# Row tiles in groups of three, expert rounds in halves, and a turn moved behind the scores

### Which function is being tuned?

```
h = einsum('bhid,oi,od->bho', x, weighted_sum, weight)
h = h + attention(layernorm(h))        # 16 heads of 16, each query sees 13 neighbours, softmax, projection
xn2 = layernorm(h)
grouped = xn2.reshape(B, 16, 32, 256)                       # groups of 32 positions
logits  = einsum('bgtd,des->bgtes', grouped, controller)    # 128 experts
perm    = (logits + tie == max over t of it)                # each expert picks one position per group
dispatched = einsum('bgtd,bgtes->bgesd', grouped, perm)
inner      = relu(einsum('bgesd,desf->bgesf', dispatched, f1) + bias)      # 32 wide
inter      = einsum('bgesf,esfd->bgesd', inner, f2)
out        = h + einsum('bgesd,bgtes->bgtd', inter, perm)
```

### What was edited?

The turn of batch 2's normalised rows goes from before batch 3's scores to after them, and from banks 0 and 1 to banks 2 and 3; its two high parts go between batch 3's exponentials on ScalarE and its two low parts between the row sums and the attention rows on VectorE. The row tiles from the ninth on are picked in groups of three, which go round seven banks (batch and half change inside a group). The second expansion is cut in halves around the first contraction, and each later expansion goes between the two halves of the contraction before it. Job numbers and the shares of ScalarE and VectorE in the copies follow.

```diff
-        L01 += 1
-        PERM_TURN = L01 - 2
-        L2 -= 1
+        PERM_TURN = L01 - 1
+        L3 += 1
+        XN2_TURN = (L2 - 1, L3 - 1)
...
-        ROW_BANKS = ((4, 5, 6, 7), (4, 5, 6, 7), (0, 1, 4, 5), (6, 7, 3, 0), (1, 4, 5, 6), (7, 3, 0, 1), (4, 5, 6, 2), (7, 3, 0, 1))
+        CYCLE = (0, 1, 4, 5, 6, 7, 3)
+        ROW_BANKS = ((4, 5, 6, 7), (4, 5, 6, 7), *(tuple(CYCLE[(4 * i + c) % 7] for c in range(4)) for i in range(6)))
...
-                turn_xn2(b, after(PREP, ja + 3 if b < 2 else L01 - 1))
+                if b < 2:
+                    turn_xn2(b, after(PREP, ja + 3))
                 scores(b + 1, jw + 2, (0, 1))
...
             scores(3, LW - 1, (3,))
...
+            pe.wait_ge(xn2_ready, 12)
+            for i in range(2):
+                turn4(2 + i, XN2_TURN[i], [xn2[:, t, i * P:(i + 1) * P] for t in range(8, 12)])
+
+            def dispatch(first, count):
+
+                units = [(u // 4, u % 4) for u in range(first, first + count)]
+                for b in sorted({i // 2 for i, c in units}):
+                    pe.wait_ge(xn2_ready, 4 * (b + 1))
+                    if b < 2:
+                        pe.wait_ge(copied[b], PREP[b] + PERM_TURN + 1)
+                    else:
+                        k, job = (PERM2, PERM3)[b - 2]
+                        pe.wait_ge(copied[k], job + 1)
+                for i, c in units:
                     room(*row_tile(i, c))
                 for t in range(TILES):
-                    for c in range(4):
-                        k, rows = row_tile(i, c)[0], slice(32 * c, 32 * c + 32)
+                    for i, c in units:
+                        b, half, k, rows = i // 2, i % 2, row_tile(i, c)[0], slice(32 * c, 32 * c + 32)
                         last = nc.tensor.matmul(bank[k][:, t * P:(t + 1) * P], xn2[rows, 4 * b + t, half * P:(half + 1) * P],
...
-            dispatch(0)
-            route(2, after(PREP, L01), *ROUTE2)
+            dispatch(0, 4)
+            route(2, after(XN2_TURN, 1), *ROUTE2)
             turn_xn2(3, XN_TURN)
-            dispatch(1)
-            route(3, after(XN_TURN, 1), *ROUTE3)
+            dispatch(4, 4)
+            route(0, after(XN_TURN, 1), *ROUTE3)
             turn_perms(2, *PERM2)
-            dispatch(2)
-            dispatch(3)
-            dispatch(4)
+            for first in (8, 11, 14):
+                dispatch(first, 3)
             turn_perms(3, *PERM3)
-            dispatch(5)
-            dispatch(6)
-            dispatch(7)
+            for first in (17, 20, 23, 26, 29):
+                dispatch(first, 3)
...
+                order = [(q, k) for k in range(2) for q in range(ROUND)] if rnd == 0 else [(q, k) for q in range(ROUND) for k in range(2)]
+                if part is not None:
+                    order = order[ROUND * part:ROUND * (part + 1)]
...
             expand(0)
-            expand(1)
-            for rnd in range(4):
+            expand(1, 0)
+            contract(0, 0)
+            expand(1, 1)
+            contract(1, 0)
+            for rnd in range(1, 4):
                 contract(0, rnd)
+                if rnd < 3:
+                    expand(rnd + 1)
                 contract(1, rnd)
-                if rnd < 2:
-                    expand(rnd + 2)
...
             last_probs(1)
+            high(2, XN2_TURN[0], xnT_high[:, 0, :], late_high)
             exps(3, 3)
             last_evens(0)
+            high(3, XN2_TURN[1], xnT_high[:, 1, :], late_high)
...
             for t in range(3):
                 row_sums(3, t)
+            late_low(0)
             last_odds(0)
             row_sums(3, 3)
             last_odds(1)
+            late_low(1)
...
             even_experts(0)
-            even_experts(1)
             for n in range(16):
                 take_contracted(dve, nc.vector.tensor_copy, n, 1)
-                if n in (3, 7):
-                    even_experts(n // 4 + 2)
+                if n in (1, 5, 9):
+                    even_experts(n // 4 + 1)
```

More of the change, by code:

```diff
@@ L201, in build @@
         early2_added, early2_rstd, stat2_done, aggr2_done, eps2_added, rstd2_ready = (sem(n) for n in ("early2_added", "early2_rstd", "stat2_done", "aggr2_done", "eps2_added", "rstd2_ready"))
-        xn2_ready = sem("xn2_ready")
+        xn2_ready, late_high = sem("xn2_ready"), sem("late_high")
         tied, gmax_done = sem("tied"), sem("gmax_done")
@@ L527, in out_proj, with route @@
                 last.then_inc(filled[k], 1)
-            def route(b, jobs, k, job):
+            def route(turned, jobs, k, job):
                 for i in range(2):
-                    pe.wait_ge(copied[i], jobs[i])
+                    pe.wait_ge(copied[turned + i], jobs[i])
                 room(k, job)
@@ L629, in _ @@
                     value_rows(t, j2 + 6, j3 + 6)
-                turn_xn2(b, after(PREP, ja + 3 if b < 2 else L01 - 1))
+                if b < 2:
+                    turn_xn2(b, after(PREP, ja + 3))
                 scores(b + 1, jw + 2, (0, 1))
                 if b < 2:
-                    route(b, after(PREP, ja + 4), 2, j2 + 8)
+                    route(0, after(PREP, ja + 4), 2, j2 + 8)
                 scores(b + 1, jw + 2, (2,))
             scores(3, LW - 1, (3,))
[L637 to L645, removed]
-                for c in range(4):
+            pe.wait_ge(xn2_ready, 12)
[11 more added lines that the diff above has]
+                for i, c in units:
                     room(*row_tile(i, c))
                 for t in range(TILES):
-                    for c in range(4):
-                        k, rows = row_tile(i, c)[0], slice(32 * c, 32 * c + 32)
+                    for i, c in units:
+                        b, half, k, rows = i // 2, i % 2, row_tile(i, c)[0], slice(32 * c, 32 * c + 32)
                         last = nc.tensor.matmul(bank[k][:, t * P:(t + 1) * P], xn2[rows, 4 * b + t, half * P:(half + 1) * P],
@@ L691, in all_dispatched, with expand @@
                             pe.wait_ge(copied[k], job + 1)
-            def expand(rnd):
+            def expand(rnd, part=None):
                 s = rnd % 2
                 pe.wait_ge(f1_loaded[rnd], 32)
+                order = [(q, k) for k in range(2) for q in range(ROUND)] if rnd == 0 else [(q, k) for q in range(ROUND) for k in range(2)]
+                if part is not None:
+                    order = order[ROUND * part:ROUND * (part + 1)]
                 if rnd == 0:
@@ L698, in expand @@
                 room(4 + s, ROW_END[4 + s] + rnd // 2)
-                for q, k in [(q, k) for k in range(2) for q in range(ROUND)] if rnd == 0 else [(q, k) for q in range(ROUND) for k in range(2)]:
+                for q, k in order:
                     if rnd == 0 and (q, k) == (0, 1):
@@ L708, in expand @@
                                                 stop=((q, k) == (ROUND - 1, 1)) if rnd == 0 else (k == 1), tile_position=(0, 32 * j))
-                last.then_inc(filled[4 + s], 1)
+                if part != 0:
+                    last.then_inc(filled[4 + s], 1)
             def contract(half, rnd):
@@ L958, in _ @@
                 queries(1, jw + 1)
-                take_xn(ja + 3 if b < 2 else L01 - 1)
+                if b < 2:
+                    take_xn(ja + 3)
             act.wait_ge(v_written[0], 16 * BATCH)
@@ L986, in _ @@
             keep_perms(2, *PERM2)
-            take_dispatched(act, nc.scalar.copy, 2, (0, 1, 2))
-            take_dispatched(act, nc.scalar.copy, 3, (0, 1, 3))
+            take_dispatched(act, nc.scalar.copy, 2, (0, 1, 3))
+            take_dispatched(act, nc.scalar.copy, 3, (0, 2, 3))
+            keep_perms(3, *PERM3)
             take_dispatched(act, nc.scalar.copy, 4, (1, 3))
-            keep_perms(3, *PERM3)
-            take_dispatched(act, nc.scalar.copy, 5, (0, 2))
-            take_dispatched(act, nc.scalar.copy, 6, (1, 3))
+            take_dispatched(act, nc.scalar.copy, 5, (1, 3))
+            take_dispatched(act, nc.scalar.copy, 6, (0, 1, 3))
             take_dispatched(act, nc.scalar.copy, 7, (1, 3))
@@ L1001, in _ @@
             odd_experts(0)
-            odd_experts(1)
             for n in range(16):
                 take_contracted(act, nc.scalar.copy, n, 0)
-                if n in (3, 7):
-                    odd_experts(n // 4 + 2)
+                if n in (1, 5, 9):
+                    odd_experts(n // 4 + 1)
             with act.Fori(0, NT // 2) as i2:
@@ L1241, in _ @@
                 value_rows(3, j2 + 6, j3 + 6)
-                take_xn(n + 5)
+                if b < 2:
+                    take_xn(n + 5)
                 row_maxima(b + 1, 0, jw + 2)
@@ L1257, in last_odds, with late_low @@
                     in1=even[:, t % 2, :].rearrange("p (n d) -> p n d", d=HD), op0=ALU.mult, op1=ALU.add).then_inc(copied[k], 1)
+            def late_low(i):
+                dve.wait_ge(late_high, i + 1)
```

(11 more changed lines are left out.)

### Where does the old version spend its time?

The page is one execution under the profiler, slowest core; times in us unless marked ns, Lnnn a source line. Parts: engine busy times, 40 slices in busy tenths (PEclk is TensorE's granted clock), DMA queues, the critical chain, the costliest instruction groups (busy, mean ns, idle before and its releaser), DMA issues.

```text
span 254.6 us, 8017 instructions
## 1 busy us (share of the span) xinstructions
PE 236.4 (93%) x3352; PEld 206.0 (81%) x3352; DVE 174.0 (68%) x395; ACT 120.7 (47%) x237; POOL 58.1 (23%) x66
## 2 busy tenths in 40 slices
PE   7899889999999999999999999979876979889995
PEld 7899679998888998888799889858665879876662
DVE  3646725787857777966788785797975366666773
ACT  5553644355451455634245546174576244553331
POOL 8802401223611112540113361153200000000000
PEclk9999999999999999999999999999999799999999
DMA  6933968830049822015900595754996000002222
GB/s 200 355 49 90 314 186 155 233 130 3 0 102 186 198 100 82 4 23 153 158 1 3 214 399 138 170 80 109 215 214 129 5 3 5 3 3 82 85 82 86
DMA packets 36153, 30.20 MB, mean 119 GB/s; under 512 B 21542, under 2 KB 32022, under 8 KB 36118
## 3 DMA queue, kind: packets, MB, share of 16 engines
q1 hardware_dynamic: 32822, 28.90, 44.4%
q10 hardware_dynamic: 3296, 0.79, 1.6%
HBM read 23.28 MB, written 4.35 MB: 109 GB/s over the span
## 4 chain that ended last, share of the span: by engine, by line
PE 73%; SPq 9%; DVE 6%; DMA 4%; issue 4%; ACT 1%; POOL 0%; DVEq 0%
PE bank L386 23%; PE bank L376 19%; PE bank L723 6%; SPq L321 5%; PE bank L485 5%; PE bank L467 4%; PE bank L704 4%; PE bank L752 4%; DMA f_bias_sb<-L_ffn_bias 4%; PE bank L651 3%; PE bank L499 2%; SPq L274 1%; PE bank L521 1%; PE bank L526 1%; PE bank L523 1%
## 5 line engine op out<-in xcount | busy, mean ns | idle before, releaser
L1371 POOL TENSOR_TENSOR score<-score,row_max 128x512 f32<-128x512 f32 x16 | 16.8, 1049 | 70.7 <-DVE row_max L1073 70.7
L1019 DVE TENSOR_TENSOR xT_low<-bank,xT_high 128x512 fp32r<-128x512 f32 x32 | 20.6, 686 | 17.2 <-ACT xT_high L794 17.0
L794 ACT CAST xT_high<-bank 128x512 fp32r<-128x512 f32 x32 | 17.4, 595 | 18.7 <-PE bank L376 18.7
L815 ACT COPY h<-bank 128x256 f32<-128x256 f32 x16 | 6.0, 373 | 25.0 <-DVE stat L1029 25.0
L376 PE MATMUL bank<-ident,x_sb 128*128 128x128 f32 x128 | 17.0, 275 | 0.5 <-ACT f_biasT L790 0.4
L1330 DVE COPY mixed<-bank 128x512 f32<-128x512 f32 x16 | 11.1, 692 | 8.4 <-PE bank L376 8.4
L790 ACT COPY mixed<-bank 128x512 f32<-128x512 f32 x16 | 9.4, 586 | 15.4 <-PE bank L376 15.4
L376 PE MATMUL bank<-ident,interT_a 128*128 128x128 f32 x64 | 15.6, 285 | 0.9 <-DVE interT_b L772 0.9
L467 PE MATMUL bank<-k_bd,q_eo 128*32 128x128 f32 x512 | 15.6, 274 | 0.0
L376 PEld LDWEIGHTS bank<-ident,x_sb 128*128 128x128 f32 x128 | 14.1, 141 | 1.8 <-issue 1.6
L723 PE MATMUL bank<-inner_bd,f_sb 64*128 64x128 f32 x256 | 15.1, 274 | 0.0
(11 more groups left out here) (159 smaller groups left out, 591.7 us busy)
## 6 DMA issues: line engine op xcount, KB each, us to landing
x_sb<-x SPq DMA_DIRECT2D x16, 512.0 KB, 5.7
f_sb<-L_ffn_f SPq DMA_DIRECT2D x32, 128.0 KB, 4.4
v_bd<-v_scratch SPq DMA_DIRECT2D x16, 136.0 KB, 4.3
v_scratch<-v_sb SPq DMA_DIRECT2D x8, 256.0 KB, 2.2
f_early<-L_ffn_f SPq DMA_DIRECT2D x4, 512.0 KB, 5.4
out<-y_sb SPq DMA_DIRECT2D x16, 128.0 KB, 1.7
k_bd<-kT SPq DMA_DIRECT2D x14, 128.0 KB, 2.6
v_bd<-v_scratch SPq DMA_DIRECT2D x14, 120.0 KB, 3.1
```

The costliest lines, as they stand in the source:

```text
L794: nc.scalar.copy(dst, bank[i][:, :]).then_inc(high_done[i] if done is None else done, 1)
L1019: nc.vector.tensor_tensor(dst, bank[i][:, :], high_part.bitcast(F32), ALU.subtract).then_inc(copied[i], 1)
L1371: nc.gpsimd.tensor_tensor(rows, rows, row_max[:, t, :].unsqueeze(2).broadcast_to([P, 16, KEYS]), ALU.subtract).then_inc(shifted, 1)
```

### How fast was the old version?

| | |
|---|---|
| median of 3 runs | 256.36 us (255.34 to 257.71) |
| profiled execution | 256.52 us, its span 254.6 us |
| TensorE matmul busy | 236.4 us (93%) |
| VectorE busy | 174.0 us (68%) |
| ScalarE busy | 120.7 us (47%) |
| GpSimd busy | 58.1 us (23%) |
| mean granted TensorE clock | 0.993 of full speed |

### What happened to the run time?

New time over old: 1.0041, so close to no change.

The changed kernel takes 257.62 us (median of 20 runs, 256.36 to 258.56), the kernel before 256.42 us (20 runs, 255.34 to 258.2). The ratio is 1.0041, 95% interval 1.0025 to 1.0057: the change costs about 1.05 us (0.0041 x 256.4), where 1.6 us of gain was forecast.

What follows compares the result with a forecast made beforehand. TensorE, busy 93% of the span, was taken to bound the kernel wherever the change acts. Gains of 0.2, 0.5 and 0.9 us summed to 1.6 us off 256.4: 254.8 us, 8 times in 10 between 252.6 and 256.8.

Steps and rivals of the forecast that it cites:

- Row tiles in threes: Row-tile groups: seven banks remove most of 1.5 and 0.8 us waits for copies, eight groups replace six; 0.5 us gain.
- The prediction's objection: Row tiles: a group of four takes 1.17 us, three should hardly be shorter, and eight groups replace six.
- The prediction's slow case: Groups of three cost 1.17 us each, no wait saved, expansion idle stays: about 259 us; slower by over 1%: 0.07.
- Scores first: Batch 3's scores to exponentials start about 1 us earlier, second value product stays near 170.2 us; 0.2 us gain.
- Halves: Expert rounds: contractions between half expansions break up 2.5 us of "issue" idle, first contraction waits about 0.8 us; 0.9 us gain.

### Why was the prediction wrong?

The main cause of the loss is a bank. In the new cycle the last of the 32 row tiles falls on bank 4, and the first expansion fills bank 4, so TensorE stands until ScalarE has copied that last tile: 1.15 us in the trace of the changed kernel, with no such wait before. From the end of the row tiles to the second stretch of the expansions the changed kernel takes 4.73 us, and 3.53 us with that wait gone. Exchanging banks 4 and 6 in the cycle and nothing else brought the ratio to the kernel before from 1.0041 (1.0025 to 1.0057) to 0.9993 (0.9970 to 1.0017), 1.2 us; giving the last tile bank 4 in the kernel before brought that one to 1.0054 (1.0026 to 1.0081).

- *Row tiles in threes: most of 2.3 us of waits removed, two groups added, 0.5 us gained.* This is the step that failed. The waits between groups did fall, to 0.7 us, but the prediction looked only at how one group waits for another. It never followed the new bank table past its end, to the step that takes a bank over after the last group: the first expansion, and so it put the 1.15 us at nothing. Apart from that wait the 0.5 us did not come either. The prediction's objection was right: a group of three is hardly shorter than one of four (four groups of three in a row took 4.12 us, 1.03 us each; two of four in a row 2.09 us, 1.05 us each), and TensorE's work on these row tiles grew from 7.37 to 8.86 us, 1.5 us, about as much as the 1.6 us that the waits gave back. With the banks exchanged, groups of three are not told apart from groups of four (0.9993 and 1.0013 of the kernel before, the rest of the change being in both). The prediction's slow case, 259 us, held the length of a group for the danger; the loss came from elsewhere.
- *Scores first: lead of about 1 us, 0.2 us booked.* The mechanism was right. The probabilities came 1.47 us earlier (164.78 against 166.25 us) and the second value product did not (170.49 against 170.22 us). With the turn moved behind the scores and nothing else changed the ratio was 1.0013 (0.9984 to 1.0041). That the wait is for the spread of the values into v_bd is read from the trace, where the product begins 0.09 us after the last piece lands (170.40 us); no run took that transfer away.
- *Halves: 2.5 us of "issue" broken up, 0.9 us booked.* The size was wrong, and it came out at nothing: with the expert rounds in halves and nothing else changed the ratio was 0.9997 (0.9965 to 1.0028). The wait ahead of the first contraction was foreseen at 0.8 us and measured 0.86 us. But the prediction took it as already paid for within the 0.9 us, while the "issue" idle fell only from 2.5 to 1.6 us, so one cancels the other.
- *Range.* 252.6 to 256.8 us left out the measured 257.62 us, since all three terms were put down as gains and the only way to slower that was thought of was the length of a group. That the time stayed within 1% of before, given a chance of 0.61, is luck as far as the reasons go: gains that did not come and a loss that was not thought of.

### What carries over to other kernels?

When buffers are handed out in a new order, follow each one past the end of the loop to whoever takes it over next: the user that matters may be the next stage, and one entry of a table was worth 1.2 us here. Let the last work of a stage land in the buffers that the next stage needs latest. An engine that starts earlier gains nothing where it then meets a transfer whose start has not moved.

### What did the runs show of the hardware?

Some "issue" idles of TensorE, those in the expansions, go with packets on the queue that loads instructions. The row for that queue in the profile page of the kernel before, and the same in that of the changed kernel, reads:

```profile
q8 instruction: 27, 0.44, 0.8%
```

27 packets for 0.44 MB are 16 KB each. In the changed kernel with banks 4 and 6 exchanged TensorE stood still from 198.90 to 200.31 us, and between 197.0 and 200.3 us one such packet was all that moved on the DMA queues:

```profile
DMA packets 1, 0.02 MB, mean 5 GB/s; under 512 B 0, under 2 KB 0, under 8 KB 0
...
q8 instruction: 1, 0.02, 2.6%
```

The Trainium skill, page "Runtime: NRT & Kernel Launch", section "Instruction fetch mechanics", says that the sequencer refills its store in blocks of 16 KiB over a DMA queue of its own and that crossing a block is mostly hidden. The size agrees with the trace. The hiding does not seem to, in this stretch: idles of 1.41 us (banks exchanged), 1.53 us (before) and 1.50 us (the changed kernel with the scores put back) stand in the expansions, whose 128 matmuls of a round take 1.99 us. By the packet records the transfers of 16 KB ended at 198.95, 203.73 and 202.62 us, and TensorE went on 1.36, 1.24 and 1.34 us later. In the changed kernel such a packet ended at 200.35 us and the second stretch of the expansions began 1.49 us later, while the wait for the last row tile and a low clock had filled the time before it: hence its small "issue" idle. No run here changed the number of instructions, and the records do not say whose instructions a packet holds, so the link is read from the traces and not tested.

The wait had a companion in the clock. Windows of TensorE's clock around the first expansion (window, us, busy, granted clock, share of DMA, GB/s), changed kernel first, then with the banks exchanged:

```profile
194.00:198.00 4.00, 2.59 (x54) 1.00 0.21 42
198.00:202.00 4.00, 3.55 (x128) 0.57 0.02 4
```

```profile
194.00:198.00 4.00, 3.09 (x105) 1.00 0.07 12
198.00:202.00 4.00, 2.21 (x128) 1.00 0.02 4
```

Right after the 1.15 us wait the granted clock is 0.57 of full speed on average over 4 us, that is mostly the lower level of 1.2 GHz; without the wait it stays at 2.4 GHz. But the wait does not always bring the fall at once: with the scores put back the granted clock was 1.00 from 198 to 202 us, through the same wait and most of the stretch of expansion behind it, and 0.60 from 206 to 210 us, in the first contraction. The trace before also has a low stretch here, after its 1.41 us idle, while the clock stayed at 1.00 after the 1.41 us idle with the banks exchanged. Over the repeated runs the mean granted clock was 0.991 for the changed kernel and 0.996 with the banks exchanged. Around the first expansion the wait cost about the same at either level in these traces (4.62 us at full clock and 4.73 us at the lower one, against 3.53 us without it); how much of the 1.2 us over the whole kernel is clock rather than waiting stays open.
